# Attention on one core: three buffers of exponentials, and each step's outputs in one piece behind the second maxima

## The chip, the cores and the metric

The kernel runs on one core of a Trainium2 chip. The metric is the device time of one execution in microseconds (us); lower is better. The engines of the core work side by side and are tied together by semaphores: TensorE multiplies into PSUM banks, ScalarE computes exponentials, VectorE reduces, GpSimd converts, and SyncE issues most transfers.

## The reference, cut to what matters

One transformer block on x of shape (2, 1024, 288): a modulated layer norm, attention with 16 heads of 18 columns, a projection, and a mixture of four experts with the top two chosen. The change lies in attention alone:

```python
qkv = (h @ w_qkv + b_qkv).reshape(B, N, 3, nh, hd).transpose(2, 0, 3, 1, 4)
q, k, v = (qkv[0], qkv[1], qkv[2])
attn = jax.nn.softmax(jnp.einsum('bhqd,bhkd->bhqk', q, k) * hd ** (-0.5), axis=-1)
o = jnp.einsum('bhqk,bhkd->bhqd', attn, v).transpose(0, 2, 1, 3).reshape(B, N, C)
```

## The kernel before

Attention works on groups of four heads: 8 groups (2 batches of 4), each in 16 steps. A step takes one tile of 128 keys and one half of the queries (512), for four heads; steps 0 to 7 of a group are the first half of the queries, steps 8 to 15 the second. A half is called a turn.

Softmax needs the maximum of a row before the exponential. So the scores are computed twice. The first time, `maxima` (L1210) multiplies a block of 128 queries by 512 keys into a bank of `m_ps`, two blocks at a time, and VectorE reduces the pair (L1132). The maxima of a turn are transposed (`rows`, L1217), split into two parts by VectorE and sent by DMA into two more rows of the operand `stack`, so that the second multiplication, `score` (L1249), gives scores with the maximum already taken off. The maxima run 44 blocks ahead of the steps, four blocks (two pairs) to a step; 117 of the 128 steps hold maxima. In steps without them, the last eleven, the scores use two banks of `m_ps` besides their own three.

Of a step t, TensorE computes four scores, `score(t, 0)` to `score(t, 3)`, each into the next of the three banks of `s_ps` (`S_BANKS`). They are numbered through by `score_item`; number k waits until `slot_free` is k + 1, that is, until the contents of number k - 3 have been read. ScalarE reads each with `exponential` (L1089), which writes `probs` and counts `slot_free` up. `values(t, ...)` (L1269) then multiplies the step's `probs` with the values and adds into the one bank `o_ps`; each head has its own 32 partitions of the output. It waits until all four exponentials of its step are done. When its last matmul is done it counts `pv_free` up, and the first exponential of a step waits on that count until the buffer of `probs` that it writes has been used.

The order on TensorE is written out by hand in the loop over t. `score(t + 1, 0)` comes in step t already, and the outputs of step t - 1 are made in step t, in two halves of 256 columns (`VALUE_PARTS` of 2): one after `score(t, 2)`, one at the end of the step. The step's maxima, and what stands in their list besides, lie between: `items[:1]` after `score(t, 1)`, `items[1:2]` before the second half of the outputs, the rest behind. In one step of eight the second item of three is `rows`, in another it is `outputs` (L1223), which transposes finished outputs.

After the eighth step of a turn ScalarE copies `o_ps` to `o_sb` (`out_of_bank`, L1096), behind the exponentials of the step in which the turn's last outputs are made, and the first `values` of the next turn waits for the copy.

Twelve steps also hold a `project` (L475): seven matmuls that make queries or keys of a later group, in one of the three score banks. ScalarE copies the result (L1081), GpSimd splits it, SyncE sends it to `stack`.

Of the kernel before, what the change touches and what calls it, by code (L numbers as in the profile page):

```python
# [7 lines left out]
ACT = mybir.ActivationFunctionType  # L8
# [7 lines left out]
P = 128  # L16
# [6 lines left out]
GH = 4  # L23
# [3 lines left out]
HALF = N // 2  # L27
KT = N // P
# [15 lines left out]
SCALE = HD ** -0.5  # L44
# [802 lines left out]
STEPS = 2 * KT  # L847
# [2 lines left out]
PAIR_BLOCKS = 2  # L850
S_BANKS = 3
TAIL_BANKS = S_BANKS + 2
AHEAD = 44
VALUES_AT = (13, 14, 15, 17, 18, 19, 20, 21)
VALUES_BESIDE_MAXIMA = 3
RATE = 4
VALUE_PARTS = 2


def score_item(g, st, h):  # L860

    before = sum(GH * STEPS + len(UNITS_IN.get(i, ())) for i in range(g))
    return LEAD_SLOTS + before + GH * st + h + sum(st > at for at in UNITS_IN.get(g, ()))


def proj_item(n):

    if n < SETUP_UNITS + LEAD_UNITS:
        return n - SETUP_UNITS
    return next(score_item(g, st, GH - 1) + 1 for g in UNITS_IN for st in UNITS_IN[g] if UNITS_IN[g][st] == n)  # L870


class MaxPlan:


    def __init__(self):
# [3 lines left out]
        self.turn(self.lead, "rows", 0)  # L880
        self.maxima(self.lead, AHEAD)
        due = []
        for t, items in enumerate(self.steps):
            g, st = t // STEPS, t % STEPS
            begun = self.block // BLOCKS
            self.maxima(items, AHEAD + RATE * t + 2)
            for turn in due:
# [3 lines left out]
            if st == 2 and g >= 1:  # L891
                self.turn(items, "out", 2 * g - 1)
            self.maxima(items, AHEAD + RATE * (t + 1))
            due = range(begun, self.block // BLOCKS)
# [19 lines left out]
def attention(nc, sb, pb, sem, w_qkv, ident, v_aug, wqk, wv, heads, o_dram, late, outputs_in, mod_late):  # L914
# [7 lines left out]
    ctx = ExitStack()  # L922
    with ctx:
# [4 lines left out]
        rowmax = sb(ctx, "rowmax", [P, 2, GH * QT])  # L928
        rows_hi = sb(ctx, "rows_hi", [GH * QT, P], F32R)
        rows_lo = sb(ctx, "rows_lo", [GH * QT, P], F32R)  # L930
        probs = sb(ctx, "probs", [P, 2, GH, HALF])
        o_sb = sb(ctx, "o_sb", [P, HALF])
        rsum = sb(ctx, "rsum", [P, 2, QT * GH])
        o_norm = sb(ctx, "o_norm", [P, QT * GH, HD])
# [14 lines left out]
        pv_free = sem(ctx, "pv_free")  # L949
# [10 lines left out]
        def score_bank(k):  # L960

            spare = [m_ps[i][:, 1] for i in range(2)]
            first = [s_ps[(plan.tail + i) % S_BANKS][:] for i in range(S_BANKS)]
            return s_ps[k % S_BANKS][:] if k < plan.tail else (first + spare)[(k - plan.tail) % TAIL_BANKS]

        def load_rows_of_max(eng, g, half, some=(0, 1)):

            eng.wait_ge(max_free, 2 + plan.rows_at[2 * g + half] + 1)
            for j in range(PAIRS):
                for part in some:  # L970
                    row = heads.MAX_ROW + part
                    eng.dma_start(f32(stack[g % heads.STACKS][row:row + heads.BLOCK + 1:heads.BLOCK, j, 0, half])
                                  .rearrange("a (t n) -> a t n", t=QT),
                                  f32((rows_hi, rows_lo)[part][j * 2 * QT:(j + 1) * 2 * QT])).then_inc(rows_ld[half][j], 16)
# [97 lines left out]
        @block.scalar  # L1072
        def _(act):

            act.sem_inc(slot_free, S_BANKS)

            def project(n):
                k, width = proj_item(n), heads.unit(n)[3]
                act.wait_ge(slot_mm, k + 1)
                act.wait_ge(parts_ok, heads.parts_count(n - 1))  # L1080
                nc.scalar.activation(heads.proj_f[0:width], s_ps[k % S_BANKS][0:width], ACT.Identity,  # L1081
                                     bias=heads.bias(n)).then_inc(slot_free, 1)

            def exponential(g, st, h):
                k = score_item(g, st, h)
                act.wait_ge(slot_mm, k + 1)
                if h == 0:
                    act.wait_ge(pv_free, 16 * g + st + 1)
                nc.scalar.activation(probs[:, st % 2, h], score_bank(k), ACT.Exp, scale=SCALE)\  # L1089
                  .then_inc(slot_free, 1)  # L1090

            def out_of_bank(turn):
                act.wait_ge(pv_free, 2 + KT * (turn + 1))
                if turn >= 1:
                    act.wait_ge(max_mm, plan.out_at[turn - 1] + 1)
                nc.scalar.copy(o_sb[:], o_ps[:]).then_inc(o_evac, 1)  # L1096

            def value(i):
                act.wait_ge(slot_mm, LEAD_UNITS + i + 1)
                nc.scalar.copy(v_aug[:, KT + i, :, 0:HD],  # L1100
                               s_ps[(LEAD_UNITS + i) % S_BANKS][:, 0:C].rearrange("p (h d) -> p h d", d=HD))\
                  .then_inc(slot_free, 1)

            heads.load_stack(act, 0, (3,))
            for n in range(SETUP_UNITS, SETUP_UNITS + LEAD_UNITS):
                project(n)
            for i in range(VALUES_BESIDE_MAXIMA):
                value(i)
            load_rows_of_max(act, 0, 0, (1,))
            for i in range(VALUES_BESIDE_MAXIMA, KT):  # L1110
                value(i)
            for g in range(GG):
                for st in range(STEPS):
                    for h in range(GH):
                        exponential(g, st, h)
                    if st == 0 and g >= 1:
                        out_of_bank(2 * g - 1)
                    if st == KT:
                        out_of_bank(2 * g)
                    if st in UNITS_IN.get(g, {}):  # L1120
                        project(UNITS_IN[g][st])
            out_of_bank(2 * GG - 1)

        @block.vector
# [51 lines left out]

        @block.tensor
        def _(pe):
            pe.sem_inc(pv_free, 2)

            def project(n, some):
                k = proj_item(n)
# [52 lines left out]
            def score(t, h):  # L1235
# [9 lines left out]
                else:  # L1245
                    pe.wait_ge(slot_free, k + 1 - (TAIL_BANKS - S_BANKS))
                    pe.wait_ge(max_free, 2 + plan.last_max + 1)
# [4 lines left out]
            def values(t, part, parts):  # L1252

                g, st = t // STEPS, t % STEPS
                half, kt = st // KT, st % KT
                if part == 0:
                    pe.wait_ge(slot_free, S_BANKS + score_item(g, st, GH - 1) + 1)
                    if kt == 0:
                        n = 2 * g + half
                        if n == 0:  # L1260
                            pe.wait_ge(zero_ok, 1)
                        else:
                            pe.wait_ge(o_evac, n)
                tile = (g // NG) * KT + kt
                if tile >= KT:
                    pe.wait_ge(v_bias_ok, kt + 1)
                cols = slice(part * HALF // parts, (part + 1) * HALF // parts)
                for h in range(GH):
                    mm = nc.tensor.matmul(o_ps[h * HP:h * HP + HA, cols], v_aug[:, tile, (g % NG) * GH + h],  # L1269
                                          probs[:, st % 2, h, cols], start=(kt == 0 and part == 0),  # L1270
                                          stop=(kt == KT - 1 and part == parts - 1))
                if part == parts - 1:
                    mm.then_inc(pv_free, 1)
# [23 lines left out]
            for t in range(STEPS * GG):  # L1297
                g, st = t // STEPS, t % STEPS
                items = plan.steps[t]
                unit = UNITS_IN.get(g, {}).get(st)  # L1300
                if score_item(g, st, 0) >= plan.tail:
                    for h in range(1, GH):
                        score(t, h)
                    for it in items:
                        item(*it)
                    values(t - 1, 0, 1)
                    if t + 1 < STEPS * GG:
                        score(t + 1, 0)
                    continue
                score(t, 1)  # L1310
                for it in items[:1]:
                    item(*it)
                score(t, 2)
                if t >= 1:
                    values(t - 1, 0, VALUE_PARTS)
                score(t, 3)
                if unit is None:
                    score(t + 1, 0)
                else:
                    project(unit, slice(0, 4))  # L1320
                for it in items[1:2]:
                    item(*it)
                if t >= 1 and VALUE_PARTS > 1:
                    values(t - 1, 1, VALUE_PARTS)
                if unit is not None:
                    project(unit, slice(4, len(PRODUCTS)))
                    score(t + 1, 0)
                for it in items[2:]:
                    item(*it)
# [835 lines left out]
```

## Time and profile before

| what | us |
|---|---|
| median of 3 runs | 881.06 |
| lowest and highest | 880.4, 894.69 |
| span of the profiled execution | 878.2 |
| TensorE busy | 807.6 |
| VectorE busy | 559.7 |
| ScalarE busy | 480.0 |
| exponentials (L1089, 495 of 512 into this group) | 269.5 |
| maxima reduced on VectorE (L1132) | 301.4 |
| outputs on TensorE (L1269) | 158.3 |

The span runs from the first to the last instruction of the profiled execution; the time of a run also holds what lies around it. Busy times are shares of the whole kernel, and the steps of attention fill only the part from 98 to 469 us. A matmul's start is recorded; its end is modelled, so the distance from one start to the next tells more than the busy time.

### The profile page before, as it was taken

How to read it: one execution, taken by the hardware profiler on the slowest of the kernel's cores; microseconds unless marked ns; L12 is line 12 of the kernel's file. 1: busy time of each engine (PE TensorE's matmuls, PEld its weight loads, DVE VectorE, ACT ScalarE, POOL GpSimd, SP SyncE). 2: the span in 40 equal slices, each digit the busy share in tenths (PEclk: the TensorE clock that was granted, in tenths of full speed). 3: DMA queues.
4: the chain of work that ended last, by engine and by line, in shares of the span. 5: the costliest groups of instructions: out<-in, count | busy, mean ns of one | idle time of the engine just before them, and what ended most of it. 6: DMA issues, size and time to landing. Idle time of an engine off the chain costs nothing. (4 is left out here: it accounts for less than half of the span.)

```text
span 878.2 us, 16928 instructions
## 1 busy us (share of the span) xinstructions
PE 807.6 (92%) x5995; PEld 549.8 (63%) x5995; DVE 559.7 (64%) x986; ACT 480.0 (55%) x971; POOL 307.4 (35%) x297
## 2 busy tenths in 40 slices
PE   4979999999999999999999872699999999999994
PEld 2765544434444433443435641699999999999994
DVE  5668879997677988999933868155454444444441
ACT  2541568887666877888885663344333333333331
POOL 5746200000221001003820780565554434444432
PEclk9999999999999999999999995799999999999998
DMA  9021302422030212224124951443322222221211
GB/s 262 5 57 32 75 2 59 128 59 54 8 88 23 64 41 48 57 50 122 56 68 133 282 189 56 116 121 63 79 43 39 42 39 44 37 46 35 47 26 20
DMA packets 48858, 61.93 MB, mean 71 GB/s; under 512 B 16324, under 2 KB 42802, under 8 KB 48276
## 3 DMA queue, kind: packets, MB, share of 16 engines
q1 hardware_dynamic: 39635, 47.70, 19.6%
q0 software_dynamic: 8400, 12.12, 8.4%
q8 instruction: 53, 0.87, 0.4%
q10 hardware_dynamic: 745, 1.04, 0.4%
q14 instruction: 25, 0.20, 0.1%
HBM read 32.73 MB, written 15.46 MB: 55 GB/s over the span
## 5 line engine op out<-in xcount | busy, mean ns | idle before, releaser
L1132 DVE TENSOR_REDUCE negmax<-m_ps 128x2 f32<-128x1024 f32 x256 | 301.4, 1220 | 48.9 <-PE m_ps L1210 47.4
L1089 ACT ACTIVATE probs<-s_ps 128x512 f32<-128x512 f32 x495 | 269.5, 605 | 49.0 <-PE o_ps L1269 37.0
L1249 PE MATMUL s_ps<-stack 56*128 56x512 f32 x495 | 167.3, 467 | 1.6 <-ACT proj_f L1081 0.6
L1269 PE MATMUL o_ps<-probs,v_aug 128*19 128x256 f32 (+1 forms) x1952 | 158.3, 396 | 2.9 <-ACT probs L1089 1.4
L1210 PE MATMUL m_ps<-stack 54*128 54x512 f32 x512 | 139.5, 446 | 0.0
L1249 PEld LDWEIGHTS s_ps<-stack 56*128 56x128 f32 x495 | 71.0, 184 | 102.5 <-ACT probs L1089 90.4
L2130 PE MATMUL gate_bank<-weights,ht_hi 128*128 x630 | 127.1, 296 | 0.4 <-DVE ht_lo L2026 0.4
L2106 PE MATMUL h_ps<-weights,xt_hi 128*128 x525 | 115.4, 351 | 4.7 <-DVE xt_hi L2019 4.7
L1852 ACT CAST ht_hi<-ht_ps 128x384 fp32r<-128x384 f32 x105 | 43.5, 488 | 117.9 <-PE ht_ps L2117 117.9
L1804 POOL DMA_INDIRECT out<-res,ido x35 | 56.9, 1627 | 138.7 <-DVE res L2048 138.4
L2130 PEld LDWEIGHTS gate_bank<-weights,ht_hi 128*128 128x128 f32 x630 | 101.4, 189 | 0.6 <-issue 0.6
L2106 PEld LDWEIGHTS h_ps<-weights,xt_hi 128*128 128x128 f32 x525 | 94.1, 193 | 5.3 <-issue 5.3
L2130 PE MATMUL gate_bank<-weights,ht_lo 128*128 x315 | 93.1, 296 | 0.0
L1846 ACT ACTIVATE hid<-h_ps 128x384 f32<-128x384 f32 x105 | 51.5, 493 | 70.0 <-PE h_ps L2106 70.0
L1269 PEld LDWEIGHTS o_ps<-probs,v_aug 128*19 128x19 f32 x1952 | 33.5, 96 | 80.8 <-issue 52.3
L2048 DVE SCALAR_TENSOR_TENSOR res<-gate_bank,cws,scale 128x288 f32<-128x288 f32 x35 | 18.1, 518 | 90.7 <-PE gate_bank L2130 90.7
L1210 PEld LDWEIGHTS m_ps<-stack 54*128 54x128 f32 x512 | 58.1, 185 | 24.7 <-DVE negmax L1132 11.7
L1035 POOL CAST parts<-proj_f 126x512 fp32r<-126x512 f32 (+1 forms) x16 | 9.7, 609 | 177.6 <-ACT proj_f L1081 177.6
L2018 DVE TENSOR_TENSOR xt_lo<-tx_ps,xt_hi 128x256 fp32r<-128x256 f32 x35 | 14.9, 425 | 84.0 <-ACT xt_hi L1841 84.0
L2130 PEld LDWEIGHTS gate_bank<-weights,ht_lo 128*128 128x128 f32 x315 | 59.3, 188 | 0.0
L2026 DVE TENSOR_TENSOR ht_lo<-ht_ps,ht_hi 128x384 fp32r<-128x384 f32 x105 | 52.1, 551 | 5.4 <-ACT ht_hi L1852 5.3
L2106 PE MATMUL h_ps<-weights,xt_lo 128*128 x210 | 54.8, 342 | 0.0
(223 smaller groups left out, 1055.1 us busy)
## 6 DMA issues: line engine op xcount, KB each, us to landing
stack<-parts SPq DMA_DIRECT2D x81, 144.0 KB
w_raw<-in_L_cond_w SPq DMA_DIRECT2D x9, 432.0 KB, 4.0
w_raw<-in_L_cond_w SPq DMA_DIRECT2D x9, 384.0 KB, 3.3
xn_scratch<-h SPq DMA_DIRECT2D x16, 192.0 KB, 1.9
x_in<-in_x SPq DMA_DIRECT2D x4, 576.0 KB, 8.8
o_scratch<-o_norm SPq DMA_DIRECT2D x16, 144.0 KB, 2.4
o_in<-o_scratch SPq DMA_DIRECT2D x16, 144.0 KB, 3.4
xr<-in_x SPq DMA_DIRECT2D x16, 144.0 KB, 4.2
```

What stands on the lines that cost most here:

```text
L1089: nc.scalar.activation(probs[:, st % 2, h], score_bank(k), ACT.Exp, scale=SCALE)\
L1132: nc.vector.tensor_reduce(negmax[:, half, first:first + count], m_ps[n % 2][:], AX.X, ALU.max, negate=True)\
L1210: mm = nc.tensor.matmul(m_ps[n % 2][:, i], stack[s][r, j, 0, half, qt * P:(qt + 1) * P], stack[s][r, j, 1, kh], start=True, stop=True)
L1249: nc.tensor.matmul(score_bank(k), stack[s][r, j, 1, kt // QT, (kt % QT) * P:(kt % QT + 1) * P], stack[s][r, j, 0, half], start=True, stop= ...
L1269: mm = nc.tensor.matmul(o_ps[h * HP:h * HP + HA, cols], v_aug[:, tile, (g % NG) * GH + h], probs[:, st % 2, h, cols], start=(kt == 0 and p ...
L1804: nc.gpsimd.indirect_dma_start(out_rows, bass.IndirectOffsetOnAxis(ap=ido[:, j:j + 1], axis=0), res[j % 2][:], None, compute_op=ALU.add).t ...
L1846: nc.scalar.activation(hid[:, c * UPC:(c + 1) * UPC], h_ps[c][:, 0:UPC], ACT.Gelu_apprx_tanh)\
L1852: nc.scalar.copy(ht_hi[:, 3 * c:3 * (c + 1)], ht_ps[c][:]).then_inc(hthi_ok, 1)
L2026: nc.vector.tensor_tensor(ht_lo[:, s], ht_ps[c][:], f32(ht_hi[:, s]), ALU.subtract)\
L2048: nc.vector.scalar_tensor_tensor(out=res[j % 2][:], in0=y_ps[:, 0:C], scalar=cws[:, j % 2:j % 2 + 1], in1=scale[:], op0=ALU.mult, op1=ALU. ...
L2106: mm = nc.tensor.matmul(h_ps[c][:, 0:UPC], (xt_hi, xt_lo)[xs][:, xk], words(j, (3 * ws + wk) * H + c * UPC, UPC), start=(i == 0), stop=(i ...
L2130: mm = nc.tensor.matmul(y_ps[:, 0:C], hs[:, ht], words(j, 5 * H + (HT * ws + ht) * C, C), start=False, stop=(ht == HT - 1 and i == 2))
```

## The change

`probs` gets three buffers in place of two, and the buffer is chosen by the number of the step over all groups. `pv_free` starts at three, and the waits on it count accordingly. `VALUE_PARTS` becomes 1: the outputs of step t - 1 are made in one piece of 512 columns, at the place of the former second half, behind the second item of the step. The place of the former first half, between `score(t, 2)` and `score(t, 3)`, stays empty.

```diff
+PROB_BUFS = 3
-VALUE_PARTS = 2
+VALUE_PARTS = 1
-        probs = sb(ctx, "probs", [P, 2, GH, HALF])
+        probs = sb(ctx, "probs", [P, PROB_BUFS, GH, HALF])
                 if h == 0:
-                    act.wait_ge(pv_free, 16 * g + st + 1)
-                nc.scalar.activation(probs[:, st % 2, h], score_bank(k), ACT.Exp, scale=SCALE)\
+                    act.wait_ge(pv_free, STEPS * g + st + 1)
+                nc.scalar.activation(probs[:, (STEPS * g + st) % PROB_BUFS, h], score_bank(k), ACT.Exp, scale=SCALE)\
             def out_of_bank(turn):
-                act.wait_ge(pv_free, 2 + KT * (turn + 1))
+                act.wait_ge(pv_free, PROB_BUFS + KT * (turn + 1))
-            pe.sem_inc(pv_free, 2)
+            pe.sem_inc(pv_free, PROB_BUFS)
-                                          probs[:, st % 2, h, cols], start=(kt == 0 and part == 0),
+                                          probs[:, t % PROB_BUFS, h, cols], start=(kt == 0 and part == 0),
                 score(t, 2)
-                if t >= 1:
-                    values(t - 1, 0, VALUE_PARTS)
                 score(t, 3)
                 if unit is None:
                     score(t + 1, 0)
...
                 for it in items[1:2]:
                     item(*it)
-                if t >= 1 and VALUE_PARTS > 1:
-                    values(t - 1, 1, VALUE_PARTS)
+                if t >= 1:
+                    values(t - 1, 0, VALUE_PARTS)
                 if unit is not None:
                     project(unit, slice(4, len(PRODUCTS)))
                     score(t + 1, 0)
```

## Rows read from the trace of the kernel before

**Rows 1.** Busy times by stage: us, PE, PEld, DVE, ACT, POOL, clock, DMA, GB/s

```profile
98.00:445.00 347.00, 344.00 (x2949) 140.47 (x2949) 292.97 (x304) 268.09 (x494) 55.89 (x57) 1.00 0.22 56
360.00:382.00 22.00, 21.92 (x205) 8.75 (x197) 20.18 (x23) 18.00 (x34) 0.00 (x0) 1.00 0.07 16
445.00:466.00 21.00, 19.93 (x127) 6.41 (x127) 2.29 (x6) 19.83 (x41) 5.82 (x4) 1.00 0.28 79
```

**Rows 2.** The page's costliest groups, exponentials: busy, mean ns, idle before, its releaser

```profile
L1089 ACT ACTIVATE probs<-s_ps 128x512 f32<-128x512 f32 x495 | 269.5, 605 | 49.0 <-PE o_ps L1269 37.0
```

**Rows 3.** Order of time on TensorE, one plain step: start, us, instructions

```profile
365.68 0.50 PE L1249 MATMUL s_ps<-stack 56*128 56x512 f32 x1
...
366.35 0.63 PE L1269 MATMUL o_ps<-probs,v_aug 128*19 128x256 f32 x8
366.91 0.60 PE L1249 MATMUL s_ps<-stack 56*128 56x512 f32 x2
...
367.68 0.63 PE L1269 MATMUL o_ps<-probs,v_aug 128*19 128x256 f32 x8
368.24 0.50 PE L1249 MATMUL s_ps<-stack 56*128 56x512 f32 x1
```

**Rows 4.** Order of time on TensorE, the same place eight steps later

```profile
387.48 0.50 PE L1249 MATMUL s_ps<-stack 56*128 56x512 f32 x1
```

**Rows 5.** Order of time on TensorE in the last eleven steps

```profile
448.23 1.05 PE L1269 MATMUL o_ps<-probs,v_aug 128*19 128x512 f32 x8
449.21 0.51 PE L1249 MATMUL m_ps<-stack 56*128 56x512 f32 x2
```

**Rows 6.** Order of time, a score and the exponential that waited for it

```profile
176.51 0.50 PE L1249 MATMUL s_ps<-stack 56*128 56x512 f32 x2
...
177.04 0.60 ACT L1089 ACTIVATE probs<-s_ps 128x512 f32<-128x512 f32 x1 [0.24 <-PE s_ps L1249]
```

**Rows 7.** Order of time, the step behind one with a projection

```profile
239.10 0.50 PE L1249 MATMUL s_ps<-stack 56*128 56x512 f32 x2
...
239.21 0.69 ACT L1081 ACTIVATE proj_f<-s_ps,bqk 126x512 f32<-126x512 f32 x1 [2.40 <-PE s_ps L475]
...
239.80 2.27 ACT L1089 ACTIVATE probs<-s_ps 128x512 f32<-128x512 f32 x4
...
239.95 0.18 PEld L1249 LDWEIGHTS s_ps<-stack 56*128 56x128 f32 x1 [0.55 <-ACT proj_f L1081]
...
242.21 0.50 PE L1249 MATMUL s_ps<-stack 56*128 56x512 f32 x1
```

**Rows 8.** Order of time on TensorE, from score(t+1, 0) to the outputs

```profile
370.00 0.50 PE L1249 MATMUL s_ps<-stack 56*128 56x512 f32 x1
...
370.66 0.41 PE L1269 MATMUL o_ps<-probs,v_aug 128*19 128x256 f32 x4
```

**Rows 9.** Order of time on TensorE, steps with output transposes and with row maxima

```profile
372.45 0.60 PE L1249 MATMUL s_ps<-stack 56*128 56x512 f32 x2
...
373.56 0.63 PE L1269 MATMUL o_ps<-probs,v_aug 128*19 128x256 f32 x8
...
380.76 0.60 PE L1249 MATMUL s_ps<-stack 56*128 56x512 f32 x2
...
381.50 0.63 PE L1269 MATMUL o_ps<-probs,v_aug 128*19 128x256 f32 x8
```

**Rows 10.** Order of time on TensorE, a step with a projection

```profile
234.57 0.62 PE L1249 MATMUL s_ps<-stack 56*128 56x512 f32 x2
...
236.11 0.95 PE L475 MATMUL s_ps<-stretch,wqk_hi 128*126 128x512 f32 x3
```

**Rows 11.** Order of time on TensorE, the first step

```profile
97.85 0.50 PE L1249 MATMUL s_ps<-stack 56*128 56x512 f32 x2
...
99.03 0.99 PE L1249 MATMUL s_ps<-stack 56*128 56x512 f32 x2 [0.22 <-ACT probs L1089]
```

## The prediction

> **What bounds the kernel now.** I read the page first, then the table by stage, then the order of time inside single steps. The chain that ended last reaches back only into the stage behind attention, so the page's fourth part says nothing of the place of the change; the table by stage has to. In the 347 us in which scores, maxima and outputs run together, TensorE is shown busy 344.0 us, VectorE 293.0, ScalarE 268.1, at the full granted clock (1.00 of 2.4 GHz) [rows 1]. No engine but TensorE is full, and a busy TensorE is modelled, so I ask at each seam of a step what the next matmul waited for. ScalarE's exponentials stand idle 49.0 us in all, 37.0 of them waiting for the outputs (o_ps) [rows 2]: that is the wait which the third buffer is to end.
>
> I count a step from the start of `score(t, 1)` (s1) to that of `score(t+1, 1)`. A plain step today runs: s1 with a pair of maxima and s2, two pairs of matmuls in 366.35 - 365.68 = 0.67, so 0.335 a pair; first half of the outputs V, 366.91 - 366.35 = 0.56; s3, then score(t+1, 0), which I call s0', and the second maxima; second half of V, 368.24 - 367.68 = 0.56; s1 again after 2.56 [rows 3]. Eight steps, with one that copies o_ps, one that transposes outputs and one that transposes the row maxima, take 387.48 - 365.68 = 21.80 [rows 3, 4].
>
> **The change part by part.**
>
> *One piece instead of two.* The last eleven steps already make V in one piece: eight matmuls of 512 columns from 448.23, the next matmul at 449.21, so 0.98 [rows 5]. Two halves take 2 x 0.56 = 1.12. This edit alone saves 0.14 a step, and eight weight loads and eight matmuls. The Trainium skill's page "Perfetto Trace Analysis", section Matmuls, says that larger matmuls are more efficient than smaller ones; this row agrees, and by the rule alone the sum would be 117 x 0.14 = 16 us less, 865. I don't end there, because the half that goes also did something else.
>
> *V moves behind the second maxima.* There are three score banks, so s0' may start only when the exponential of s1 of the same step has freed its bank (`slot_free` at k+1). Today the first half of V lies between s2 and s3 and hides that latency. After the change s1, s2, s3 and s0' are issued with only the first maxima between them. The latency from rows: a score's start to its exponential, with ScalarE idle and waiting for it, 177.04 - 176.51 = 0.53; the exponential 0.60 [rows 6]; from the end of a ScalarE release to the score that waited, 239.95 - (239.21 + 0.69) = 0.05 [rows 7]. Together s0' starts no earlier than 1.18 after s1. Without a wait it would come at 0.67 + 0.10 = 0.77. TensorE runs in the written order, so the second maxima and V stand behind s0' and wait too, and the next s1 stands behind V. That closes a loop: s1, its exponential, s0', maxima, V, next s1.
>
> The rest of the loop: where s0' was late and had a maxima pair behind it, it took 370.66 - 370.00 = 0.66 to V [rows 8]; V in one piece 0.98 [rows 5]. A plain step becomes 1.18 + 0.66 + 0.98 = 2.82. ScalarE is not late in it: s0' of the step before is issued 1.64 before s1, just after an exponential ended, and the three exponentials ahead of that of s1 need 3 x 0.60 = 1.80 of the 1.64 + 0.53 = 2.17 there are.
>
> *The other kinds of step.* The copy of o_ps waits for the V just ended and goes ahead of the two exponentials; there s1 to s0' is 370.00 - 368.24 = 1.76 today with V between [rows 3, 8], and the copy's wait is the same event after the change: 1.76 + 0.66 + 0.98 = 3.40. With the output transposes s0' (the second of two from 372.45, so 372.55) to V is 1.01, and the second maxima come behind V: 1.18 + 1.01 + 0.98 + 0.335 = 3.51. With the row maxima s0' (380.86) to V is 0.64: 1.18 + 0.64 + 0.98 + 0.335 = 3.14 [rows 9]. Eight steps: 5 x 2.82 + 3.40 + 3.51 + 3.14 = 24.15, against 21.80: 2.35 more, 0.29 a step.
>
> *Steps with a projection.* 117 steps have maxima (44 + 4 x 117 = 512 blocks); 12 hold a projection and 12 follow one, 93 do neither. A projection takes the bank of s1's exponential as well; today it starts 236.11 - 234.57 = 1.54 after s1, past half of V, then 1.18 at best; V then costs 0.42 more: +0.06 a step [rows 10]. In the step behind, the exponential of s1 is the second after the projection's copy; the four there are (2.27 - 0.60) / 3 = 0.56 apart. So 239.80 + 0.56 + 0.60 + 0.05 = 241.01, 1.91 after s1 at 239.10; 1.91 + 0.66 + 0.98 = 3.55 against 242.21 - 239.10 = 3.11: +0.44 [rows 7].
>
> *The third buffer.* No instruction is added; 8 KB of a partition are. `pv_free` starts at 3 and every wait for it counts 3, so the copy of o_ps waits for the same V as before, and an exponential waits for a V one step older. V(t-1) now ends with step t, after the first exponential of step t+1 would want to start: with two buffers that would lengthen the loop, with three it is never waited for. The cover that makes the buffer cost nothing is the age of that V, a step; the 37.0 us of idle ScalarE go, but come back as waits for scores, since ScalarE had nothing overdue: 268.1 of 347 us. The Trainium skill ("Perfetto Trace Analysis", Optimization Strategy) says that a gap that repeats can mean that buffers for the next tile are missing. By that the added buffer would set the time free; that is rival one below.
>
> *What does not move.* VectorE needs 20.18 in 22.00 us today [rows 1], 20.0 per eight steps, below 24.15. No DMA, and nothing on SP's or POOL's queue, is added or passed. The last eleven steps have five banks and V in one piece already; ScalarE sets them (19.83 of 21.00 us [rows 1]): no change.
>
> **The sum.** 93 x 0.294 = 27.3; 12 x 0.06 = 0.7; 12 x 0.44 = 5.3; together 33.3. The profiled span would go from 878.2 to 911.5. The median of the runs, 881.06, lies 2.9 over that span; the same on top gives 914.4.
>
> *Bounds.* The loop is a price that no step of today's trace shows whole. Below: V's fixed part, 0.14, may overlap the next s1; 117 x 0.14 = 16 less, 897. Above: step 0 is the one step without V between. There s3 waited for ScalarE, and s0', the second of the row, began at 99.03 + 0.99 - 0.49 = 99.53, 1.68 after s1 at 97.85 [rows 11]: 0.50 more than my 1.18, 972 if every step did so. But there all four scores started from empty banks, with s(t, 0) at the time of s1; behind V it is 1.64 ahead, so I stay near the lower figure and let the range hold a quarter of that, 0.125 a step or 15 us: 928.
>
> **Rivals.**
> *One, faster: s0' does not wait.* ScalarE, freed of its 37 us, would run so far ahead that the exponential of s1 is done by 0.77. Then a plain step is four pairs and V, 1.34 + 0.98 = 2.32, and VectorE's 20.0 per eight steps decides: 1.8 x 117 / 8 = 26 less, 855. For it: 37.0 us of waits do vanish. Against it: the exponential can't start before its own score, s1 stands behind V, and step 0 shows s3 and s0' waiting. It decides only where 1.18 falls under 0.77. Chance 0.06.
> *Two, no difference: both seams overlap.* The next s1 hides V's 0.14, and s0' pairs with the maxima behind it, three matmuls in one and a half pairs, 0.50 for 0.66. Then 2.52, some 0.30 less a step, takes back the 33 us: about 880. Against it: rows 8 have s0' and the maxima together already, and it needs both. Chance 0.08.
> *Three, far slower: the clock falls.* TensorE would stand idle some 0.4 us in each step. The stage holds 1.00 today, and in the last steps TensorE was idle 1.07 of 21.00 us without losing it [rows 1]. At 1.2 GHz, the matmul part of a step, 0.67 + 0.66 + 0.98, would take twice as long: 2.3 x 117 = 270 more, near 1180. The Trainium skill ("TensorE: Matmul & The Clock Gate", A second HAM failure mode) tells of a kernel whose short idle spells between groups of matmuls made the clock swing. No row here shows that. Chance 0.02.
>
> **How the numbers follow.** My own case, the loop of 2.82, has 0.84, and 897 to 928 as its range; I leave out a twentieth of it at the upper end and the three rivals, so 8 in 10 lie there. A difference of 2%, 17.6 us, is about what can be told from no change here. Faster by more: 0.06 (rival one). Within: rival two and the low edge of my case, 0.09. Slower: 0.85.
>
> **What would show it.** Right: V as 1,024 matmuls of 512 columns at 0.98 to the next; ScalarE's idle before exponentials moved from o_ps to s_ps; s0' 1.18 after s1 with a wait for ScalarE ahead of it, plain steps of 2.82, eight steps of about 24; VectorE's share down; the stage behind attention as long as now. Wrong: plain steps under 2.56, or s0' at 0.8 after s1, would refute the loop; plain steps of 2.82 with another total would mean that I mispriced the copy, transpose or projection steps.

## The result, and the profile after

The changed kernel took 920.01 us in the median of four runs, the kernel before 885.54 over its four. The ratio is 1.043 with a 95% interval of 1.038 to 1.048: slower, by more than 2%. It is formed from the fast runs alone, without the 894.69 us of the kernel before, and so is not the quotient of the two medians. The profiled execution has a span of 917.3 us against 878.2, which is 39.1 more. From s1 of step 0 to that of step 117, the stretch with maxima, it is 483.77 - 100.21 = 383.6 us against 444.92 - 97.85 = 347.1. So 36.5 of the 39.1 us lie in the stretch where the change is made; 2.4 lie ahead of it and 0.2 behind.

The table by stage after (same columns as [rows 1]), the whole stretch:

```profile
100.00:484.00 384.00, 353.97 (x2023) 132.38 (x2021) 299.48 (x304) 255.75 (x495) 55.77 (x57) 1.00 0.20 51
```

The page's costliest groups after (busy, mean ns, idle ahead and its releaser, as in [rows 2]):

```profile
L1133 DVE TENSOR_REDUCE negmax<-m_ps 128x2 f32<-128x1024 f32 x256 | 305.9, 1222 | 81.1 <-PE m_ps L1211 80.8
L1090 ACT ACTIVATE probs<-s_ps 128x512 f32<-128x512 f32 x495 | 256.5, 609 | 87.5 <-PE s_ps L1250 87.5
L1250 PE MATMUL s_ps<-stack 56*128 56x512 f32 x495 | 180.9, 449 | 26.8 <-ACT probs L1090 25.3
...
L1270 PE MATMUL o_ps<-probs,v_aug 128*19 128x512 f32 x1024 | 135.8, 602 | 1.4 <-ACT probs L1090 1.4
```

The 37.0 us in which exponentials waited for o_ps [rows 2] are gone, all of them, and 87.5 us of waiting for scores stand there instead. TensorE, which was busy 344.0 of 347 us, now shows waits for ScalarE ahead of scores. No engine is full any more: each waits for another in turn.

One plain step after, on TensorE in order of time (to be set beside [rows 3]; a line with x2 gives the start of the first of two matmuls):

```profile
395.03 0.49 PE L1250 MATMUL s_ps<-stack 56*128 56x512 f32 x1
395.03 0.73 PE L1211 MATMUL m_ps<-stack 54*128 54x512 f32 x2
395.37 0.62 PE L1250 MATMUL s_ps<-stack 56*128 56x512 f32 x2
396.21 0.49 PE L1250 MATMUL s_ps<-stack 56*128 56x512 f32 x1 [0.21 <-ACT probs L1090]
396.21 0.72 PE L1211 MATMUL m_ps<-stack 54*128 54x512 f32 x2
396.87 1.05 PE L1270 MATMUL o_ps<-probs,v_aug 128*19 128x512 f32 x8
397.85 0.50 PE L1250 MATMUL s_ps<-stack 56*128 56x512 f32 x1
```

s1 at 395.03, s0' at 396.21: 1.18 later, with a wait for ScalarE ahead of it. V 0.66 behind that, the next s1 0.98 behind V: 2.82. These are the loop and its three terms. The other kinds of step follow in the same view, first the one with the copy (s1 at 397.85), then that with output transposes (401.26), then that with row maxima (410.51):

```profile
399.13 0.98 PE L1250 MATMUL s_ps<-stack 56*128 56x512 f32 x2 [0.53 <-ACT probs L1090]
...
400.28 1.05 PE L1270 MATMUL o_ps<-probs,v_aug 128*19 128x512 f32 x8
401.26 0.49 PE L1250 MATMUL s_ps<-stack 56*128 56x512 f32 x1
...
402.44 0.50 PE L1250 MATMUL s_ps<-stack 56*128 56x512 f32 x1 [0.22 <-ACT probs L1090]
...
404.79 0.62 PE L1250 MATMUL s_ps<-stack 56*128 56x512 f32 x2
...
410.51 0.50 PE L1250 MATMUL s_ps<-stack 56*128 56x512 f32 x1
...
413.66 0.40 PE L1250 MATMUL s_ps<-stack 56*128 56x512 f32 x1
```

They take 3.41, 3.53 and 3.15.

### The profile page after: what moved, and what is told of

Same layout as the page of the kernel before. It is cut to its first block and busy times, and to the rows that moved or that the text cites. A ratio compares the mean times of both kernels' runs of the same rounds, so it can differ in the third digit from the quotient of the medians.

```text
span 917.3 us, 15072 instructions
## 1 busy us (share of the span) xinstructions
PE 819.4 (89%) x5067; PEld 543.8 (59%) x5067; DVE 564.2 (62%) x986; ACT 467.3 (51%) x971; POOL 307.0 (33%) x297
## 5 line engine op out<-in xcount | busy, mean ns | idle before, releaser
L1133 DVE TENSOR_REDUCE negmax<-m_ps 128x2 f32<-128x1024 f32 x256 | 305.9, 1222 | 81.1 <-PE m_ps L1211 80.8
L1090 ACT ACTIVATE probs<-s_ps 128x512 f32<-128x512 f32 x495 | 256.5, 609 | 87.5 <-PE s_ps L1250 87.5
L1250 PE MATMUL s_ps<-stack 56*128 56x512 f32 x495 | 180.9, 449 | 26.8 <-ACT probs L1090 25.3
L1250 PEld LDWEIGHTS s_ps<-stack 56*128 56x128 f32 x495 | 82.5, 185 | 167.1 <-ACT probs L1090 141.0
L1211 PE MATMUL m_ps<-stack 54*128 54x512 f32 x512 | 155.9, 455 | 0.4 <-DVE negmax L1133 0.4
L1270 PE MATMUL o_ps<-probs,v_aug 128*19 128x512 f32 x1024 | 135.8, 602 | 1.4 <-ACT probs L1090 1.4
L1211 PEld LDWEIGHTS m_ps<-stack 54*128 54x128 f32 x512 | 64.3, 185 | 38.4 <-DVE rows_lo L1151 11.9
L1785 POOL DMA_INDIRECT xg<-xn_scratch,idx x35 | 33.6, 961 | 31.5 <-DVE idx L1999 20.1
```

What stands on the lines that cost most here:

```text
L1090: nc.scalar.activation(probs[:, (STEPS * g + st) % PROB_BUFS, h], score_bank(k), ACT.Exp, scale=SCALE)\
L1133: nc.vector.tensor_reduce(negmax[:, half, first:first + count], m_ps[n % 2][:], AX.X, ALU.max, negate=True)\
L1211: mm = nc.tensor.matmul(m_ps[n % 2][:, i], stack[s][r, j, 0, half, qt * P:(qt + 1) * P], stack[s][r, j, 1, kh], start=True, stop=True)
L1250: nc.tensor.matmul(score_bank(k), stack[s][r, j, 1, kt // QT, (kt % QT) * P:(kt % QT + 1) * P], stack[s][r, j, 0, half], start=True, stop= ...
```

## The experiments

All are judged by the stretch and by the starts of s1 in it; the ratios over whole runs are too wide for differences of a few us. Within one kernel, steps at the same place of a half of the queries mostly agree to about 0.04 us wherever the granted clock was 1.00. It was 1.00 over the whole stretch in all kernels but three: the changed kernel had one short spell at 0.50, e9 and e10 had several (last section). The kinds are those of the prediction; "plain" gives the range of the 46 steps of no special kind, without the first three steps and without those just ahead of the copy. In e9 two of the 46 fell into a spell at 0.50, took 3.13 and 4.47, and are left out; in e10 the 3.45 is of such a step. The ratio is to the kernel before.

| kernel | stretch, us | plain | copy | output transposes | row maxima | ratio, 95% interval |
|---|---|---|---|---|---|---|
| before | 347.1 | 2.46 to 2.62 | 2.99 | 3.24 | 2.87 | |
| changed | 383.6 | 2.83 to 2.90 | 3.41 | 3.52 | 3.14 | 1.043, 1.038 to 1.048 |
| e1 third buffer alone | 343.1 | 2.45 to 2.60 | 2.99 | 3.15 | 2.77 | 0.992, 0.985 to 0.999 |
| e2 two halves, both behind | 382.8 | 2.84 to 2.91 | 3.42 | 3.52 | 3.15 | 1.039, 1.030 to 1.047 |
| e3 changed, two buffers | 391.9 | 2.88 to 3.05 | 3.41 | 3.67 | 3.30 | 1.043, 1.035 to 1.051 |
| e4 changed, a matmul added | 382.2 | 2.82 to 2.90 | 3.42 | 3.52 | 3.14 | 1.041, 1.033 to 1.049 |
| e8 before, the same added | 357.0 | 2.55 to 2.69 | 2.99 | 3.37 | 2.99 | 1.019, 1.013 to 1.025 |
| e9 exponential of score 0 twice | 412.4 | 2.83 to 2.93 | 3.90 | 3.52 | 3.14 | 1.072, 1.058 to 1.087 |
| e10 exponential of s1 twice | 447.3 | 3.21 to 3.45 | 3.91 | 4.01 | 3.62 | 1.126, 1.115 to 1.137 |
| e5 one piece at the first place | 353.3 | 2.44 to 2.81 | 2.70 | 3.38 | 3.18 | 1.011, 1.003 to 1.018 |
| e6 second maxima ahead of s0' | 367.4 | 2.59 to 3.14 | 3.18 | 3.24 | 2.94 | 1.025, 1.017 to 1.032 |
| e7 s0' behind V | 363.5 | 2.59 to 3.38 | 2.69 | 3.24 | 2.93 | 1.024, 1.018 to 1.030 |
| e11 e1, third item ahead | 346.7 | 2.44 to 2.48 | 2.99 | 3.23 | 3.18 | 1.002, 0.995 to 1.009 |

### Which part of the change costs: e1, e2, e3

e1 has three buffers with V in halves at the old places (this and the other edits are against the changed kernel, unless it is said otherwise):

```diff
-VALUE_PARTS = 1
+VALUE_PARTS = 2
                 score(t, 2)
+                if t >= 1:
+                    values(t - 1, 0, VALUE_PARTS)
                 score(t, 3)
...
                 if t >= 1:
-                    values(t - 1, 0, VALUE_PARTS)
+                    values(t - 1, 1, VALUE_PARTS)
```

> Three buffers, but the outputs V stay in two halves at their old places. Theory (the loop s1, its exponential, score(t+1,0), maxima, V): with half of V ahead of score(t+1,0) there is no loop; the exponential of score(t,0) no longer starts 0.19 after s1 behind the last V, so the exponential of s1 ends about 0.15 earlier, and plain steps go from 2.53 on average to about 2.47: 57 of them, 4 us, and at most 8 us less than before, ratio 0.991 to 0.996. ScalarE's 37 us of waits for o_ps go and mostly come back as waits for scores. Rival A (a third buffer is what was missing): the 37 us come off, 845 to 860. Rival B (the buffer itself costs): slower than before, towards 920.

Its exponentials on the page:

```profile
L1090 ACT ACTIVATE probs<-s_ps 128x512 f32<-128x512 f32 x495 | 267.6, 604 | 47.8 <-PE s_ps L1250 35.2
```

The stretch is 4.0 us shorter than before, as expected, and the ratio is under 1. Where it came from was another place than expected: plain steps are as before on average (2.52 against 2.53), and the gain lies in the step ahead of the copy (2.56 to 2.46) and in those with transposes (0.1 each). The waits did not go away: 47.8 us against 49.0 [rows 2], now mostly for scores. The lack of a third buffer was not what held the kernel before: it is worth 4.0 us there, not 37.

e2 keeps the place behind the maxima and makes V in two halves there:

```diff
-VALUE_PARTS = 1
+VALUE_PARTS = 2
                 if t >= 1:
                     values(t - 1, 0, VALUE_PARTS)
+                    values(t - 1, 1, VALUE_PARTS)
```

> As the changed kernel, but V in two halves one right behind the other, both behind the second maxima. Theory (the place costs): score(t+1,0) still 1.18 after s1, plain steps 2.83 + 0.14 = 2.97, 117 x 0.14 = 16 us more than the changed kernel, about 936. Rival (the long piece costs, as it keeps TensorE from the scores for 0.98 at a stretch): no difference between one piece and two in a row but the fixed part, so the same; but if what costs is a matmul of 512 columns itself, back towards 885.

```profile
404.19 0.50 PE L1250 MATMUL s_ps<-stack 56*128 56x512 f32 x1
...
405.38 0.50 PE L1250 MATMUL s_ps<-stack 56*128 56x512 f32 x1 [0.21 <-ACT probs L1090]
...
406.05 1.06 PE L1270 MATMUL o_ps<-probs,v_aug 128*19 128x256 f32 x16
407.04 0.49 PE L1250 MATMUL s_ps<-stack 56*128 56x512 f32 x1
```

s0' again 1.19 behind s1 (on TensorE in order of time, as before), so the place costs, not the one piece. But the 16 us that I had added for the second piece are missing: sixteen matmuls of 256 columns take 407.04 - 406.05 = 0.99, as eight of 512 do. The 0.14 is not paid for a piece. It goes with each visit that TensorE pays to V between scores and maxima, and two halves in a row are one visit.

e3 is the changed kernel with `PROB_BUFS = 2`.

> As the changed kernel, but two buffers of exponentials. Theory: the first exponential of a step waits for the V that ended 0.11 after s1 and starts at 0.19, that of s1 at 0.68 in place of 0.53; score(t+1,0) at about 1.33, plain steps 2.97 to 3.00, steps with the copy the same; about 95 x 0.15 = 14 us more than the changed kernel, 930 to 936. Rival (the third buffer does nothing): 920. Rival (it is worth the 37 us): 945 and more.

```profile
407.77 0.49 PE L1250 MATMUL s_ps<-stack 56*128 56x512 f32 x1
407.96 2.07 ACT L1090 ACTIVATE probs<-s_ps 128x512 f32<-128x512 f32 x4 [0.98 <-PE o_ps L1270]
```

As in the prediction's part on the buffer, the first exponential waits for the V just ended and starts 0.19 after s1. The stretch is 8.4 us longer than with three, less than the 14 I gave: steps behind transposes stay at 2.88 to 2.90, since something else sets them (below). Three buffers do belong to this place of V. They mend a loss that the place makes.

### Is there a wait that can be filled: e4 and e8

The second matmul of each first maxima pair is made twice, once in the changed kernel (e4), once in the kernel before (e8):

```diff
-            def maxima(n, turn, first, count):
+            def maxima(n, turn, first, count, again=0):
...
-                for i in range(count):
+                for i in (*range(count), *(count - 1,) * again):
...
                 for it in items[:1]:
-                    item(*it)
+                    maxima(it[0], *it[2:], again=1) if it[1] == "max" else item(*it)
```

> As the changed kernel, but the second matmul of each first maxima pair is made twice, the same values into the same place: 0.23 to 0.335 more work of TensorE between s1 and s2, in each of 116 steps. Theory: TensorE waits 0.41 for the exponential of s1 there, so the added work fills that wait and costs nothing: 918 to 924, and score(t+1,0) still 1.18 after s1. Rival (TensorE's work sets the step): 27 to 39 us more, 947 to 959.

> The kernel before with the same added matmul as in the filled version of the changed kernel: the second matmul of each first maxima pair made twice, in 116 steps. Theory: before the change TensorE has no wait of this size between s1 and s2, so the work costs what it takes: 0.2 to 0.335 a step, the stretch 23 to 39 us longer than 347, the kernel 3 to 4% slower than before. Rival (there is room for a matmul in either kernel, VectorE or ScalarE sets the step): no difference, 347 to 352.

In e4, TensorE in order of time, the added matmul at 392.52:

```profile
391.95 0.50 PE L1250 MATMUL s_ps<-stack 56*128 56x512 f32 x1
...
392.52 0.39 PE L1211 MATMUL m_ps<-stack 54*128 54x512 f32 x1
392.76 0.87 PE L1250 MATMUL s_ps<-stack 56*128 56x512 f32 x2
...
393.79 1.05 PE L1270 MATMUL o_ps<-probs,v_aug 128*19 128x512 f32 x8
394.77 0.49 PE L1250 MATMUL s_ps<-stack 56*128 56x512 f32 x1
```

The step is 2.82 as without it: 117 more matmuls cost nothing (382.2 against 383.6 us, of which some 1.2 are the changed kernel's spell at the low clock). The median of the whole runs, 927.50, lies above the 918 to 924 expected; in the profiled run the stretch began at 110.2 in place of 100.2, a difference ahead of the change (last section). In the kernel before, the same matmuls lengthen the stretch by 9.9 us, 0.08 a step. That lies between the two expectations, 0 to 5 and 23 to 39, so there was some room before as well, but not 0.2 in a step. The wait of the changed kernel is real, lies between s1 and s0', and takes work for nothing.

### What the wait is for: e9 and e10

The changed kernel with one more exponential a step, into a spare tile, ahead of that of score(t, 0) in e9 and ahead of that of s1 in e10 (`h == 1`). ScalarE's work is the same in both:

```diff
+        again = sb(ctx, "again", [P, HALF])
...
+                if h == 0 and k < plan.tail:
+                    act.wait_ge(again_ok, STEPS * g + st)
+                    nc.scalar.activation(again[:], score_bank(k), ACT.Exp, scale=SCALE).then_inc(again_ok, 1)
                 nc.scalar.activation(probs[:, (STEPS * g + st) % PROB_BUFS, h], score_bank(k), ACT.Exp, scale=SCALE)\
```

> The changed kernel with one more exponential in each of the 117 steps: that of score(t,0) is made once more, ahead of its own, into a spare tile. Theory (the loop runs through the exponential of s1 alone): that of score(t,0) ends well ahead of s1's score, so the added 0.49 of ScalarE costs nothing in plain steps (still 2.83 to 2.90), nor in steps with transposes; where the copy or a projection's copy leads ScalarE's order (15 and 12 steps) it pushes the exponential of s1 by 0.49: 13 us in all, the stretch 383.6 before to about 397. Rival (ScalarE's work as such sets the step): 117 x 0.49 = 57 us more, 441.

> The same added exponential, but that of s1 is the one made twice, its bank freed by the second. Theory: it lies in the loop, score(t+1,0) comes 1.67 after s1 in place of 1.18, plain steps 2.83 to 3.32, 117 x 0.49 = 57 us more, the stretch near 441. Rival (ScalarE has room for it, since it stands idle for about 0.8 of a step): as much as with score(t,0)'s exponential made twice.

A plain step of e9, TensorE and ScalarE in order of time, then one of e10:

```profile
413.51 0.62 ACT L1094 ACTIVATE again<-s_ps 128x512 f32<-128x512 f32 x1
...
414.43 0.50 PE L1255 MATMUL s_ps<-stack 56*128 56x512 f32 x1
...
415.61 0.49 PE L1255 MATMUL s_ps<-stack 56*128 56x512 f32 x1 [0.21 <-ACT probs L1095]
...
417.25 0.49 PE L1255 MATMUL s_ps<-stack 56*128 56x512 f32 x1
```

```profile
450.60 0.50 PE L1255 MATMUL s_ps<-stack 56*128 56x512 f32 x1
...
451.13 0.60 ACT L1094 ACTIVATE again<-s_ps 128x512 f32<-128x512 f32 x1 [0.82 <-PE s_ps L1255]
451.62 1.57 ACT L1095 ACTIVATE probs<-s_ps 128x512 f32<-128x512 f32 x3
452.27 0.50 PE L1255 MATMUL s_ps<-stack 56*128 56x512 f32 x1 [0.71 <-ACT probs L1095]
...
453.92 0.49 PE L1255 MATMUL s_ps<-stack 56*128 56x512 f32 x1
```

In e9 s0' is 1.18 after s1 and the step 2.82: the added exponential is free. In e10 the same exponential makes it 1.67 and 3.32, the 0.49 in full, with TensorE's wait grown from 0.21 to 0.71. So a plain step is set by the exponential of s1, and not by how much ScalarE has to do ahead of it. In the step with the copy, where the copy goes ahead of both exponentials, the added one costs 0.49 in e9 too (3.90 against 3.41), as expected. Both stretches came out longer than forecast, 412.4 for 397 and 447.3 for 441; the last section says where.

### Other places for V: e5, e6, e7, e11

If only the wait is at fault, other orders without it should be as fast as before or faster. e5 makes V in one piece between s2 and s3; e6 puts the second maxima ahead of s0'; e7 runs s1, maxima, s2, maxima, s3, V, s0'. The edit of e7:

```diff
                 score(t, 2)
+                for it in items[1:2]:
+                    item(*it)
                 score(t, 3)
-                if unit is None:
-                    score(t + 1, 0)
-                else:
-                    project(unit, slice(0, 4))
-                for it in items[1:2]:
-                    item(*it)
                 if t >= 1:
                     values(t - 1, 0, VALUE_PARTS)
                 if unit is not None:
-                    project(unit, slice(4, len(PRODUCTS)))
-                    score(t + 1, 0)
+                    project(unit, slice(0, len(PRODUCTS)))
+                score(t + 1, 0)
```

> Three buffers, V in one piece of 512 columns, but at the place of the former first half, between s2 and s3. Theory (the place costs, not the one piece): V again covers the exponential of s1, so score(t+1,0) does not wait; the loop that is left runs from s2 over V and s3 to the exponential that frees the next s2's bank, 0.335 + 0.98 + 1.18 = 2.50. Plain steps about 2.50, the step with the copy about 2.6, as the copy no longer follows V at once; the stretch with maxima, 347.1 us before, about 332 to 340, the kernel 7 to 15 us faster than before. Rival (one long piece keeps TensorE from the scores wherever it stands): as the changed kernel, 383 us for the stretch.

> As the changed kernel, but the second maxima (or what stands in their place) come ahead of score(t+1,0) and not behind it; V stays behind both. Theory (a latency of 1.18 from s1 to score(t+1,0), with nothing to fill it): the pair of maxima moves into the wait, 0.335 of the 0.41, so the loop is 1.18 + 0.25 + 0.98 = 2.41 and VectorE's 2.45 sets plain steps at 2.45 to 2.5; steps with the copy 3.0, the stretch 337 to 345 us, the kernel 2 to 10 us faster than before. Rival (V in one piece behind the maxima is what costs): near the changed kernel's 383.

> As the changed kernel, but in the order s1, first maxima, s2, second maxima, s3, V, projection where there is one, score(t+1,0). Theory: now s3 is the one that waits, for the exponential of score(t,0), issued just ahead of s1: 1.18 later; two pairs of maxima fill that, so nothing is left of the wait: plain steps 2.41 to 2.5, where VectorE needs 2.45. In the step with the copy one exponential less lies between, 2.5 to 2.7 in place of 2.98. The stretch about 328 to 338 us, the kernel 10 to 19 us faster than before, the fastest of all. Rival (the order does not matter as long as V is one piece at the end): 383.

All three are faster than the changed kernel, by 16 to 30 us in the stretch, and e5 brings back 30.3 of the 36.5 us with V still in one piece. None is faster than before; here I was wrong three times. Two things were missing, shown here on e7. A lone waiting score takes longer to V than I gave. In a plain step of e7, TensorE in order of time (s0' of the step before, s3, V, the next s0'):

```profile
385.61 0.50 PE L1250 MATMUL s_ps<-stack 56*128 56x512 f32 x2
...
386.79 0.50 PE L1250 MATMUL s_ps<-stack 56*128 56x512 f32 x1
387.22 1.05 PE L1270 MATMUL o_ps<-probs,v_aug 128*19 128x512 f32 x8
388.20 0.50 PE L1250 MATMUL s_ps<-stack 56*128 56x512 f32 x2
```

The waiting s3 comes 1.18 after s0' and takes 0.43 to V, not 0.25; with V's 0.98 that makes 2.59. e5 and e6 have such a loop too. In e5 it is s2 that waits for the bank of the s3 before it: s3 at 414.74, s2 at 415.93, V at 416.35, s3 at 417.33, again 2.59. And VectorE does come in. In e7, order of time, in a step behind output transposes or row maxima:

```profile
382.69 3.48 DVE L1133 TENSOR_REDUCE negmax<-m_ps 128x2 f32<-128x1024 f32 x3 [0.87 <-PE m_ps L1211]
...
383.97 0.18 PEld L1211 LDWEIGHTS m_ps<-stack 54*128 54x128 f32 x2 [1.29 <-DVE negmax L1133]
383.97 0.50 PE L1211 MATMUL m_ps<-stack 54*128 54x512 f32 x2 [0.85 <-DVE negmax L1133]
```

In the step ahead the third item, a pair of maxima, comes behind V; with the next step's two pairs VectorE then has three in a row (3.48), and TensorE waits 0.85 for a bank of m_ps. Such steps take 3.37, others 2.59. In e6 the like steps take 3.13 and most others 2.60.

e11 tries that on e1: the third item ahead of V's second half.

> The third buffer alone (V in halves at the old places), and in the steps with three items the third, a pair of maxima, ahead of the second half of V and not behind it. Theory: TensorE's work in these 29 steps stays the same and sets them (3.15 and 2.77), VectorE gets its pair 0.56 earlier, and at most the steps behind gain: 0 to 5 us less than with the third buffer alone, the stretch 338 to 343 us. Rival (VectorE's late pair is what those steps wait for): up to 0.3 in each, 9 us less, 334.

Plain steps become 2.44 to 2.48, the best of all, but steps with row maxima go from 2.77 to 3.18 and those with output transposes from 3.15 to 3.23: 346.7 against e1's 343.1. Neither theory had that loss. The trace of a step with row maxima (s1 at 392.12) shows a part of it:

```profile
394.31 0.50 PE L1211 MATMUL m_ps<-stack 54*128 54x512 f32 x2 [0.25 <-DVE negmax L1133]
```

Ahead of V the third pair comes too soon: its bank is still being read by VectorE, TensorE waits 0.25, and the second half of V stands behind it. What makes the rest of the 0.41, and the smaller loss with output transposes, stays open. e1 is the version to keep: by its ratio 0.8% faster than the kernel before, less than the 2% that count as a difference here, with an interval that ends just under 1; the 4.0 us of its stretch are the firmer figure.

## Why the prediction was right, and where it was not

*Right: direction, place and size.* 914.4 was forecast from a median of 881.06, 3.8% more; measured is a ratio of 1.043, and 920.01 lies inside 897 to 928. The stretch became 36.5 us longer where the sum has 33.3. The ends of the range follow the terms named for them to within 2 us (914.4 - 16 = 898, 914.4 + 15 = 929).

*The loop.* 1.18, 0.66, 0.98 and 2.82 stand in the plain step shown with these very figures, and in 13 of the 46 plain steps. e10 shows that the exponential of s1 is in it, e9 that the one ahead is not, e4 that the wait takes work for nothing. The copy, output transposes and row maxima were forecast at 3.40, 3.51 and 3.14 and are 3.41, 3.52 and 3.14. Eight steps take 24.43 where the sum has 24.15; the plain steps make the difference.

*Plain steps behind transposes: VectorE was left out.* I wrote that VectorE, 20.0 of 24.15 us, does not bind. Over eight steps that holds, but not in each. In the step ahead, the third item, a pair of maxima, stands behind V, and VectorE is still busy with it. Such a step after, TensorE and its weight loads (PEld) in order of time:

```profile
389.23 0.62 PE L1250 MATMUL s_ps<-stack 56*128 56x512 f32 x2
...
390.31 0.50 PE L1250 MATMUL s_ps<-stack 56*128 56x512 f32 x1 [0.23 <-ACT probs L1090]
390.71 0.19 PEld L1211 LDWEIGHTS m_ps<-stack 54*128 54x128 f32 x2 [0.22 <-DVE negmax L1133]
391.14 1.05 PE L1270 MATMUL o_ps<-probs,v_aug 128*19 128x512 f32 x8
...
392.13 0.50 PE L1250 MATMUL s_ps<-stack 56*128 56x512 f32 x1
```

s0' comes 1.08 after s1, 0.10 sooner than the 1.18 that I called the earliest; but its pair of maxima waits until 390.71 for a bank that VectorE frees, V starts 0.83 after s0' in place of 0.66, and the step takes 2.90. The waits after, summed by who waited for whom (us in total, times, longest), over the stretch:

```profile
PEld m_ps L1211 <- DVE negmax L1133: 6.9, 28, 0.4
```

One such wait in each plain step behind a late pair, 23 of them, makes 2.89 or 2.90 of 2.83. The last plain steps of a half of the queries, ten, are as long, for another reason: s0' starts 0.09 later, at 1.27. It also waits for the row maxima of the next half there; whether that second wait is what it costs, no run shows. Together 33 of 46 plain steps are 0.07 too short in my sum, 2.3 us.

*One piece saves 0.14: the sum is right, the reason wrong.* e2 shows that the 0.14 belongs to a visit to V between other matmuls, and not to the size of the piece. The Trainium skill ("Perfetto Trace Analysis", Matmuls) says that larger matmuls are more efficient; here sixteen matmuls of 256 columns in a row took the time of eight of 512, so by this trace it does not hold for the fixed cost that I put it beside.

*The third buffer costs nothing and gains little.* The waits for o_ps moved to scores, as forecast; without the buffer the changed kernel's stretch is 8.4 us longer (e3), and with it alone the old order gains 4.0 (e1). The Trainium skill's rule that a repeated gap can mean missing buffers ("Perfetto Trace Analysis", Optimization Strategy) would, had it held here, have made e1 much faster; the idle time of 49.0 us ahead of the exponentials was still 47.8 with the buffer.

*Projection steps.* +0.06 was forecast and +0.01 measured (57.3 us for twelve against 57.1); the step behind them +0.44 against (42.7 - 37.9) / 12 = +0.40. Together that is 1.0 us less than the sum has.

*Not in the sum.* 2.4 us ahead of the stretch, and about 1.2 in the first steps, where the clock was low for 3.4 us (last section). So 33.3 + 2.3 + 1.2 - 1.0 = 35.8 of the 36.5 us are accounted for. That the total came so near is in part luck, since these misses offset each other.

*The rivals.* The first, no wait at s0', fell: the wait stands in each step. The second, overlapping seams, fell at 2.82. The third, a falling clock, did not come in the changed kernel's stretch but for that one spell; in e9 and e10, where one exponential more lengthens some of the waits, it came in spells.

## What to carry to other kernels

Work that keeps a full engine busy may also hide the latency between two dependent instructions. Before moving it, write the latency from a result to the next instruction that needs its buffer (here 1.18 us), and count what still lies between. A buffer added to the waiting engine moves the wait on if the chain runs through another buffer, here the three score banks. And where three engines are each busy above 75% (the kernel before: 99, 84 and 77), an order that is right over eight steps can still lose in the one step where work bunches.

## What the runs showed of the hardware

TensorE's granted clock fell in spells. The table by stage, first of e9 at the start of a step with the copy and in the spell at the low level behind it, then of e3 and of the kernel before ahead of the stretch:

```profile
182.88:186.08 3.20, 2.16 (x16) 0.91 (x16) 1.75 (x3) 3.06 (x7) 1.30 (x4) 1.00 0.23 78
186.08:192.90 6.82, 6.82 (x28) 2.38 (x22) 3.00 (x4) 3.53 (x7) 0.69 (x1) 0.50 0.01 2
```

```profile
62.70:93.40 30.70, 29.87 (x69) 14.78 (x69) 17.48 (x15) 2.75 (x4) 13.11 (x16) 0.50 0.11 27
```

```profile
60.00:98.00 38.00, 32.83 (x143) 19.52 (x145) 26.94 (x26) 5.85 (x12) 19.58 (x24) 0.91 0.29 67
```

The granted clock was 0.50, that is 1.2 GHz, in seven spells of e9's stretch, 44 us together; ahead of the one shown TensorE, in the step with the copy, had been busy 2.16 of 3.20 us. Six of the seven begin in a step with the copy or behind a projection, where the added exponential lengthens the wait, but most such steps kept 1.00, so the longer wait alone does not bring the fall. Steps in a spell took longer: two with output transposes 5.60 and 5.69 in place of 3.52. Over all steps that meet a spell it adds up to some 17 us, against 15 above the forecast. e10 has a mean granted clock of 0.97 and is 6 us above. The changed kernel, with waits of 0.21 in plain steps and 0.53 with the copy, had one spell, from 104.4 to 107.8.

Ahead of the stretch, TensorE stayed at 0.50 for 30.7 us in e3, though busy 29.87 of them, and for about 7 us only in the kernel before; the stretch began at 107.3 us in e3 and at 97.9 in the kernel before. What TensorE computes ahead of the stretch is the same in both, so I don't put such differences of some ten us down to the change; they are why the stretch was compared and not the whole run.
